# Relative attention through a skewed scratch: one read per head, or two half reads placed between the next head's writes

## What was changed

The constant HALF = 2 and two sets of semaphores make a head's read two DMAs of 512 KB, each of two tiles. The sync queue now issues writes 0 and 1 of head g, the first half read of head g-1, writes 2 and 3 of head g, and the second half read of head g-1. A half waits for all four writes of its head, and, for its buffer, only for the two tiles of head g-4 that used that half. VectorE waits for the first half ahead of tile 0 and for the second ahead of tile 2.

```diff
@@ -700,6 +700,7 @@
 KEPT = 3
 WIN = S + P
 SP_AHEAD = 1
+HALF = TB // 2
 QUAD = 32
 PARTS = P // QUAD
 EXS = 3
@@ -859,9 +860,10 @@
             pc_ready, c_ready, s_ready, ex_ready, t_ready, et_ready, pv_ready, osb_ready, ln_ready, \
             rec_ready, on_ready, x_ready = (sem(n) for n in names)
         out_done = [sem(f"out_done{u}") for u in range(AHEAD)]
-        rel_ready = [sem(f"rel_ready{u}") for u in range(RINGS)]
+        rel_ready = [[sem(f"rel_ready{half}{u}") for u in range(RINGS)] for half in range(2)]
         rows = [scratch[u].rearrange("(t p c) -> p t c", p=P, c=WIN) for u in range(AHEAD)]
-        slanted = [bass.AP(scratch[u].tensor, P - 1, [[WIN - 1, P], [P * WIN, TB], [1, S]]) for u in range(AHEAD)]
+        slanted = [[bass.AP(scratch[u].tensor, half * HALF * P * WIN + P - 1, [[WIN - 1, P], [P * WIN, HALF], [1, S]])
+                    for u in range(AHEAD)] for half in range(2)]
         sums_of = lambda u: vals[u][:].rearrange("p t (h c) -> p t h c", c=VC)
         at = lambda b: slice(b * S, (b + 1) * S)
         head_of = lambda g: (g // H, (g % H) // MEMBERS, g % MEMBERS)
@@ -920,28 +922,31 @@
 
             @block.sync
             def _(sp):
-                def write(g):
+                def write(g, parts):
                     sp.wait_ge(pc_ready, TB * (g + 1))
                     if g >= AHEAD:
-                        sp.wait_ge(rel_ready[(g - AHEAD) % RINGS], 16 * ((g - AHEAD) // RINGS + 1))
-                    for n in range(PARTS):
+                        for half in range(2):
+                            sp.wait_ge(rel_ready[half][(g - AHEAD) % RINGS], 16 * ((g - AHEAD) // RINGS + 1))
+                    for n in parts:
                         part, cols = slice(n * QUAD, (n + 1) * QUAD), slice(P - (n + 1) * QUAD, P - n * QUAD + S)
                         sp.dma_start(rows[g % AHEAD][part, :, cols], pc[g % KEPT][part, :, cols]).then_inc(out_done[g % AHEAD], 16)
 
-                def read(g):
+                sp.wait_ge(zeroed, KEPT + GROUPS + 2)
+                def read(g, half):
                     sp.wait_ge(out_done[g % AHEAD], PARTS * 16 * (g // AHEAD + 1))
                     if g >= RINGS:
-                        sp.wait_ge(s_ready, TB * (g - RINGS + 1))
-                    sp.dma_start(rel[g % RINGS][:], slanted[g % AHEAD]).then_inc(rel_ready[g % RINGS], 16)
-
-                sp.wait_ge(zeroed, KEPT + GROUPS + 2)
+                        sp.wait_ge(s_ready, TB * (g - RINGS) + HALF * (half + 1))
+                    sp.dma_start(rel[g % RINGS][:, half * HALF:(half + 1) * HALF, :], slanted[half][g % AHEAD]).then_inc(rel_ready[half][g % RINGS], 16)
+
                 for g in range(HEADS + SP_AHEAD):
-                    if g < HEADS:
-                        write(g)
-                    if g >= SP_AHEAD:
-                        read(g - SP_AHEAD)
+                    for half in range(2):
+                        if g < HEADS:
+                            write(g, range(half * PARTS // 2, (half + 1) * PARTS // 2))
+                        if g >= SP_AHEAD:
+                            read(g - SP_AHEAD, half)
                 for u in range(RINGS):
-                    sp.wait_ge(rel_ready[u], 16 * ((HEADS - u + RINGS - 1) // RINGS))
+                    for half in range(2):
+                        sp.wait_ge(rel_ready[half][u], 16 * ((HEADS - u + RINGS - 1) // RINGS))
 
             @block.tensor
             def _(pe):
@@ -1102,8 +1107,8 @@
             def _(dve):
                 def score(g, t):
                     dve.wait_ge(c_ready, TB * g + t + 1)
-                    if t == 0:
-                        dve.wait_ge(rel_ready[g % RINGS], 16 * (g // RINGS + 1))
+                    if t % HALF == 0:
+                        dve.wait_ge(rel_ready[t // HALF][g % RINGS], 16 * (g // RINGS + 1))
                     if g >= 1:
                         dve.wait_ge(ex_ready, TB * (g - 1) + t + 1)
                     nc.vector.tensor_tensor_reduce(s[t][:], ring[content_place(TB * g + t) % RING][:], rel[g % RINGS][:, t, :], 1.0, 3.0e38, ALU.add, ALU.min,
```

## The program it belongs to

```python
q, k, val = heads(x @ Wq + bq), heads(x @ Wk + bk), heads(x @ Wv + bv)      # 8 x 16 heads, 512 x 8
pos = (_sinusoid_pos_emb(S, D) @ Wp + bp).reshape(S, H, P).transpose(1, 0, 2)
content_score = jnp.einsum('bhsp,bhtp->bhst', q + u, k)
pos_score = jnp.einsum('bhsp,htp->bhst', q + v, pos)
pos_score = _relative_shift(pos_score)       # row i of the 512 x 512 scores is shifted by its own number
weights = jax.nn.softmax((content_score + pos_score) / jnp.sqrt(jnp.float32(P)), axis=-1)
out = jnp.einsum('bhst,bhtp->bhsp', weights, val)
```

## Where the time went without the edit

| | |
|---|---|
| time, median of 3 executions | 2697.67 us (2694.72 to 2743.48) |
| profiled execution, own time | 2690.92 us |
| its span, slowest core (of 2653.5 to 2689.1 us) | 2689.1 us |
| granted TensorE clock of the cores | 0.930 to 0.948 |
| PE / DVE / ACT / POOL busy over the span | 81% / 71% / 65% / 48% |
| `score` on VectorE, 512 instructions | 350.9 us busy |
| `keep` on ScalarE (`pc` from PSUM), 512 instructions | 356.4 us busy |
| writes to the scratch, 512, issue to landing | 6.1 us median |
| reads of the scratch, 128, issue to landing | 9.5 us median |

### One profiled run, no edit

How to read it: one execution, slowest core, us unless ns; L and a number is a source line. 1 busy time by engine, 2 the same in 40 slices (tenths; PEclk the granted TensorE clock), 3 DMA queues, 4 the chain that set the end, 5 groups by cost and what they waited for, 6 DMA issues and landing times. The chain is left out here.

```text
span 2689.1 us, 49998 instructions; the slowest of 8 cores (2653.5 to 2689.1 us)
## 1 busy us (share of the span) xinstructions
PE 2169.0 (81%) x17330; PEld 1273.6 (47%) x17330; DVE 1900.3 (71%) x3191; ACT 1747.9 (65%) x3536; POOL 1296.3 (48%) x849
## 2 busy tenths in 40 slices
PE   3888888988988978677777776997888988898856
PEld 1444444444444434444444443665555646464533
DVE  2677777777777855899999998226675758576642
ACT  3888877887888856567676765325665657465612
POOL 4645544544545205688888887103241524233220
PEclk7999999999999999899999999778999999899966
DMA  4999999999999920202020100402222222223200
GB/s 133 320 313 303 308 282 299 314 291 303 302 307 323 312 86 8 41 6 37 2 41 2 25 2 9 123 1 61 64 74 67 69 74 60 76 50 89 58 1 4
DMA packets 196998, 352.29 MB, mean 131 GB/s; under 512 B 25446, under 2 KB 43756, under 8 KB 194988
## 3 DMA queue, kind: packets, MB, share of 16 engines
q1 hardware_dynamic: 195308, 346.40, 43.4%
q10 hardware_dynamic: 1440, 2.70, 0.3%
HBM read 161.84 MB, written 142.87 MB: 113 GB/s over the span
## 5 line engine op out<-in xcount | busy, mean ns | idle before, releaser
L666 POOL TENSOR_TENSOR l1a_prob<-l1a_ex,l1a_rec 128x1024 f32<-128x1024 f32 x256 | 514.9, 2012 | 84.0 <-ACT l1a_rec L623 84.0
L1109 DVE CUSTOM_DVE_ANT_0 l0a_s<-l0a_ring_psum,l0a_rel 128x512 f32<-128x512 f32 x512 | 350.9, 686 | 236.4 <-PE l0a_ring_psum L981 162.3
L1080 ACT ACTIVATE l0a_pc<-l0a_pps_psum 128x640 f32<-128x640 f32 x512 | 356.4, 697 | 90.3 <-PE l0a_pps_psum L972 87.6
L1073 ACT ACTIVATE l0a_ex<-l0a_s,l0a_ntop 128x512 f32<-128x512 f32 x512 | 368.6, 720 | 64.0 <-DVE l0a_ntop L1109 56.5
L988 PE MATMUL l0a_ring_psum<-model_ident,l0a_ex 128*128 128x128 f32 x2048 | 321.8, 281 | 73.3 <-DVE l0a_ntop L1109 70.6
L615 ACT ACTIVATE l1a_ex<-l1a_s_psum 128x1024 f32<-128x1024 f32 x256 | 262.7, 1027 | 177.8 <-PE l1a_s_psum L530 177.3
L1116 DVE COPY l0a_et<-l0a_ring_psum 128x512 f32<-128x512 f32 x512 | 351.6, 688 | 7.6 <-PE l0a_ring_psum L988 5.5
L580 DVE TENSOR_REDUCE l1a_top<-l1a_s_psum 128x128 bf16<-128x1024 f32 x256 | 311.0, 1215 | 8.1 <-PE l1a_s_psum L523 8.1
L587 DVE TENSOR_REDUCE l1a_total<-l1a_ex 128x128 f32<-128x1024 f32 x256 | 309.5, 1209 | 2.5 <-ACT l1a_ex L615 2.4
L906 POOL TENSOR_SCALAR l0a_own_k<-l0a_kk,l0a_marks 128x512 f16<-128x512 f16 x128 | 199.4, 1564 | 227.5 <-PE l0a_ring_psum L981 227.4
L988 PEld LDWEIGHTS l0a_ring_psum<-model_ident,l0a_ex 128*128 128x128 f32 x2048 | 234.2, 143 | 155.3 <-DVE l0a_ntop L1109 97.8
(11 more groups left out here) (340 smaller groups left out, 4170.9 us busy)
## 6 DMA issues: line engine op xcount, KB each, us to landing
scratch<-l0a_pc SPq DMA_DIRECT2D x512, 272.0 KB, 6.1
l0a_rel<-scratch SPq DMA_DIRECT2D x128, 1024.0 KB, 9.5
l2fa_swappedk<-l2fa_rawk SPq DMA_DIRECT2D x192, 64.0 KB, 2.0
l2fa_swappedq<-l2fa_rawq SPq DMA_DIRECT2D x192, 64.0 KB, 2.0
l2f_wqkv<-in_L_ffn_Wqkv SPq DMA_DIRECT2D x6, 1536.0 KB, 7.7
l2f_vev<-l2fa_v SPq DMA_DIRECT2D x48, 128.0 KB, 2.3
l1fw_w<-in_L_ffn_w SPq DMA_DIRECT2D x16, 256.0 KB, 6.0
l2f_wo<-in_L_ffn_Wo SPq DMA_DIRECT2D x6, 512.0 KB, 9.0
```

Of the source, the lines that this page charges most:

```text
L666: nc.gpsimd.tensor_tensor(prob[n % PROBS][:].rearrange("p b q -> p q b"), ex[n % EXS][:], rec[n % EXS][:].rearrange("p (q b) -> p q b", b= ...
L1073: nc.scalar.activation(ex[g % EXS][t][:], s[t][:], ACT.Exp, scale=-1.0, bias=ntop[:, g % 2, t:t + 1]).then_inc(ex_ready, 1)
L1080: nc.scalar.activation(pc[g % KEPT][:, t, :], p_ps[t % 2][:, first_col:first_col + WIN], ACT.Copy).then_inc(pc_ready, 1)
L1109: nc.vector.tensor_tensor_reduce(s[t][:], ring[content_place(TB * g + t) % RING][:], rel[g % RINGS][:, t, :], 1.0, 3.0e38, ALU.add, ALU.mi ...
```

## A guess before measuring

The prediction took DMA, 97% busy in the relative attention, as the bound. Removed VectorE waits of 12 to 25 us, partly returning as TensorE waits, gave about 13 us off 2697.7 us: 2684 us, between 2658 and 2708 us.

## Timing with the edit

New time over old: 1.0052, so slower.

| | before | after |
|---|---|---|
| time, median of 20 executions each | 2689.16 us | 2701.52 us |
| ratio after / before | | 1.0052, 95% interval 1.0031 to 1.0073 |
| span of the profiled execution, slowest core | 2689.1 us | 2700.0 us |
| start of the last `score`, mean of 8 cores | 961.2 us | 972.2 us |
| granted clock of the cores | 0.930 to 0.948 | 0.937 to 0.947 |

The kernel became 0.5% slower. In some executions the cores of one die or both run at a lower clock; every ratio in this document leaves these out, so it is not the quotient of the two medians beside it. The profiled executions put the loss in the stage of the change: its last score starts 11 us later on the mean of the cores. That mean uses the starts 958.1, 972.1, 953.3, 949.1, 959.4, 967.6, 962.4 and 967.3 us of before and 974.9, 972.7, 975.2, 976.4, 982.3, 970.8, 960.0 and 965.2 us of after.

What follows compares the result with a forecast made beforehand.

Steps and rivals of the forecast that it cites:

- The wait that now stands ahead of the last two writes: Sync queue, relative attention: waiting there for the earlier head's writes leaves about 1 MB or 3.5 us queued, so DMA keeps busy.
- The sync queue has room for one more issue per head: SyncE, relative attention: the added issue of about 1 us per head fits, as it waits 310.6 us for evictions.
- VectorE's waits for the read, the opening and 18.3 us of others: Relative attention: opening wait of 17.8 us shrinks a few us, 13 others totalling 18.3 us mostly vanish; 12 to 25 us.
- The stage can win at most the 3% in which DMA idles: Relative attention: DMA is busy 97% and bytes stay the same, so the gain is at most about 27 us of 900.
- The premise that the packets stay the same: Relative attention: the change moves the same bytes in the same packets; no separate size in us was given.
- The named other side: Relative attention: finer read/write alternation makes transfers 3% dearer, 27 us less 13 us gained, 2712 us; no separate chance given.

## Looking back

### Why the prediction was wrong

The prediction was 2684 us, 13 us (0.5%) faster than the 2697.67 us known then; measured was 0.5% slower, 2701.52 against 2689.16 us (ratio 1.0052, 95% interval 1.0031 to 1.0073). The time lies inside the stated range of 2658 to 2708 us; the direction was missed, and with it the mechanism that decided.

**The main cause.** The sync queue issues in order, and the first half read carries a wait: the previous head's four writes must have landed. Before, that wait stood behind all four writes of the next head. The change put it ahead of the last two. Each head's last writes then start only after the previous head's last writes have landed, and this chain of about 7.2 us (6.2 us landing, about 1 us of issuing) is as long as a head, which took 7.24 us on the slowest core and 7.09 us before. The sync queue waited 321.3 us in 126 waits for landings, against 54.1 us in 41 before (slowest core of each). DMA's share fell from 0.97 to 0.956, and the last score of the stage started 11 us later. With the half reads kept but issued behind all four writes, the kernel took 0.9931 of the time before. With a whole read, not halves, between the two pairs of writes it took 1.041. With the order of the change kept, the halves taken from one head earlier, whose writes were already down, and one more head of lead for the position scores, it took 0.9931, and with that lead alone 1.0058. So the place of the wait is the cause. The half reads are not.

**The wait that now stands ahead of the last two writes costs nothing, as 1 MB or 3.5 us is still queued and DMA should not run dry.** This step failed. It named the right wait and priced it once, as a gap to be bridged. But what is delayed by the wait is exactly what the next head's wait is for, so it feeds itself, and the thing to compare was the length of the closed chain with the time of a head. Both numbers stood in the trace of before: 6.1 us for a write to land, and 7.09 us for a head as the mean over all reads. (The prediction used 7.4 us, from a single pair of starts.) The 3.5 us of queued transfers do not shorten the chain. They are part of it, since they lie ahead of the writes whose landing is waited for. A half read and two writes had indeed been issued behind the awaited ones, in the one cycle read from the trace 6.0 and 4.9 us before the wait ended, where a half read takes a median of 6.6 us to land and a write 6.2 us. So there was still work queued, as the prediction said, and yet DMA's share fell by 0.014 (mean of the cores). Why the engines idle with this much issued is not shown.

**The sync queue has room for one more issue per head, as it waits 310.6 us for evictions.** Right for the added issues (the run with the half reads behind the writes has as many of them and was faster than before), wrong as a bound on waiting. Those waits were for work that came at its own time; after the change they were 83.0 us, and 321.3 us of another kind took their place.

**VectorE's waits for the read, the opening and 18.3 us of others, should mostly vanish, for 12 to 25 us in all.** Only the opening did what was forecast: the longest wait fell from 17.8 to 13.2 us. The rest stayed, as the gain in lead went into the chain. From 150 to 850 us the waits for the read and those put down to "issue" were 33.4 us before and 33.7 us after (means of the 8 cores). With the halves behind the writes they were 25.3 us, so the mechanism was real, with 8 us in this stretch where the prediction had 12 to 25 us for the whole stage; the last score of that run started 7 us earlier than before. The Trainium skill, in Perfetto Trace Analysis, section DMA Optimizations, says that splitting DMAs into smaller chunks may let some start sooner, and that the whole may finish sooner if the DMA engines are generally idle. The run with the halves behind the writes agrees with the first part by those 8 us, and it finished sooner (0.9931) although the DMA share before was 0.97 in this stage and not idle.

**The stage can win at most the 3% in which DMA idles, about 27 us.** This bound was not far from what the best order reached: the last score started at 936.5 us on the mean of the cores with six heads of lead and halves of an earlier head, 25 us before the 961.2 us of before. From 150 to 850 us DMA then moved 316 GB/s (mean of the cores) where it moved 305 GB/s before, 3.6% more, at a share of 1.01; so the idle share was a fair estimate of the room, and not a strict bound. The premise that the packets stay the same is nearly right: in that stretch on the slowest cores 9251 packets of 107973 were under 512 bytes after, 7835 of 108132 before.

**The named other side**, that transfers in finer alternation cost more and the time is 2712 us, had the right direction by luck, with the wrong mechanism: the same alternation moved 316 GB/s once the wait was out of the way.

The wait itself has to be there. The Trainium skill, in DMA: Bandwidth & Descriptors, section Two DMAs through the same engine are not ordered, says that a DMA which reads what an earlier one wrote must be held at the issuing engine until the first one's semaphore has come. No run here took the wait away; they only moved what stands behind it.

### What to carry to other kernels

In an in-order queue, everything behind a wait inherits it. Before moving a waiting DMA ahead of others, ask whether those others are what the same wait will be for one round later; if they are, add landing and issue times around that circle and compare the sum with the time of a round. Here they were about 7.2 us and 7.1 us, and that was enough to turn the gain into a loss. To have pieces earlier, split the transfer and leave the wait behind the independent issues (0.9931 here), or read from one round earlier, which has already landed, and give it the lead it needs (0.9931 here; without the lead 1.034).

### What the runs showed of the hardware

DMA's busy share tells only roughly what the engines move. From 150 to 850 us (means of the 8 cores) a share of 0.86 went with 270 GB/s, in the kernel with the whole read between the writes, and a share of 0.92 with 274 GB/s, with the halves of one head earlier and no more lead: 7% more share for 1.5% more bytes. At a share of 1.00 (halves behind the writes) they moved 309 GB/s, and at 1.01 (six heads of lead) 316 GB/s.

A longer time to landing is not by itself a loss. The median write took 6.2 us after the change, 8.2 us with the halves behind the writes and 8.3 us with six heads of lead, and the last two are the fastest kernels here. It is a loss where the next issue waits for it.

The stage ended about 25 us earlier with six heads of lead and halves of an earlier head. In the total the ratio of 0.9931 is about 19 us, and by its interval 5 to 32 us, so it is open whether all of it arrived. In its profiled execution the slowest core had a granted clock of 0.89 from 1000 to 2600 us, against 0.92 in that of before, and took 1745 us from the last score to the end where before took 1722 us. That is one execution of each, and whether the faster stage lowers the later clock stays open.
